# A four-stage layer kernel: padded operands in small TensorE products, and the experts' closing adds and scalings moved to GpSimd and ScalarE

### Which function is being tuned?

```python
x = x + _L0_attn_ref(_layernorm(x), ...)
x = x + _L0_ffn_ref(_layernorm(x), ...)
x = x + _L1_attn_ref(_layernorm(x), ...)
x = x + _L1_ffn_ref(_layernorm(x), ...)

# experts: routed = sum over the two chosen experts of weight * expert(x); out = routed + shared

# delta attention, H = 8 heads, key 128, value 64, one step per token
retained = jnp.einsum('bhvk,bhk->bhv', state, k_t)
rk = retained[..., None] * k_t[:, :, None, :]
vk = v_t[..., None] * k_t[:, :, None, :]
state = a4 * (state - b4 * rk) + b4 * vk
o_t = jnp.einsum('bhvk,bhk->bhv', state, q_t)

# selected attention, 16 heads of 16, 256 of 512 tokens
scores = jnp.einsum('bqhd,bkhd->bhqk', q, k) / jnp.sqrt(jnp.float32(dh))
attn = jax.nn.softmax(scores, axis=-1)
```

### Which lines change?

In the experts stage GpSimd adds the two expert rows of a batch to each other, and VectorE adds the sum to the accumulator in one instruction instead of two. The scaling of the layer norm goes from 32 VectorE instructions to 32 ScalarE ones; VectorE computes its shift. In the delta stage x5 takes 64 moving columns in place of 32 (the others' results are not read), y6 takes all 128 rows and only the 64 stationary columns whose results are used, and x6 takes all 128 rows; GpSimd zeroes the halves of X11 and Y6 that are now read, once a batch. In the select stage the score products take 32 rows of a head in place of 17; the added rows are zero in both operands.

```diff
--- before.py
+++ after.py
@@ -506,7 +506,8 @@
         keep = sb("keep", [GW, SEQ])
         stats2 = sb("stats2", [P, 2 * TT, 6])
         mv2 = sb("mv2", [P, 2 * TT, 2])
-        rstd2, vv2, tmp2 = (sb(n, [P, 2 * TT]) for n in ("rstd2", "vv2", "tmp2"))
+        vv2, tmp2 = (sb(n, [P, 2 * TT]) for n in ("vv2", "tmp2"))
+        rstd2, shift2 = (sb(n, [P, 2, 2 * TT]) for n in ("rstd2", "shift2"))
         pr = gm
         g, al = (sb(n, [P, TH, H]) for n in ("g", "al"))
         pa, zb, aa, ea = (gs[:, i * TH * H:(i + 1) * TH * H].rearrange("p (a h) -> p a h", h=H) for i in range(4))
@@ -532,7 +533,7 @@
             sem("up_ready"), sem("t1_ready"), sem("g_ready"), sem("prod_ready"), sem("sg_ready"), sem("hid_ready"))
         down_ready, acc_ready = sem("down_ready"), sem("acc_ready")
         xbTp, xbT_ready, yb_ready = sem("xbTp"), sem("xbT_ready"), sem("yb_ready")
-        added, stored = sem("added"), sem("stored")
+        paired, added, scales_ready, stored = sem("paired"), sem("added"), sem("scales_ready"), sem("stored")
         ext_set, y_loaded = sem("ext_set"), [sem(f"y_loaded{s}") for s in range(SLOTS)]
         hd_ready, hdTp, hdT_ready, pre_ready, pr_ready, prTp = (
             sem(n) for n in ("hd_ready", "hdTp", "hdT_ready", "pre_ready", "pr_ready", "prTp"))
@@ -624,7 +625,7 @@
             for b in range(SLOTS):
                 load_pairs(b)
             for b in range(BATCH):
-                sp.wait_ge(added, 2 * b + 2)
+                sp.wait_ge(added, b + 1)
                 if b + SLOTS < BATCH:
                     load_pairs(b + SLOTS)
                 sp.dma_start(tok(x_out, b), acc[:, b * TT:(b + 1) * TT, :]).then_inc(stored, 16)
@@ -661,6 +662,10 @@
                 pool.wait_ge(yb_ready, j + 1)
                 pool.indirect_dma_start(y2_d, bass.IndirectOffsetOnAxis(xb[j % XROWS][:, 0, DEST:DEST + 1].bitcast(U32), 0),
                                         yb[j % 2][:, 0, :], None).then_inc(y_stored[j % 2], 16)
+            for b in range(BATCH):
+                pool.wait_ge(y_loaded[b % SLOTS], 32 * (b // SLOTS + 1))
+                rows_y = w1[b % SLOTS]
+                pool.tensor_tensor(rows_y[:, 0, :], rows_y[:, 0, :], rows_y[:, 1, :], ALU.add).then_inc(paired, 1)
 
         @block.tensor
         def _(pe):
@@ -907,7 +912,16 @@
                     turn_block(j + 1, (j + 1) % 2)
                 up_block(j, j % SLOTS, 6, NU)
 
+            def scale_rows(i):
+                act.wait_ge(scales_ready, i + 1)
+                for t in range(2 * TT):
+                    m = act.activation(h[:, 2 * TT * i + t, 0:DIM], acc[:, 2 * TT * i + t, :], ACT.Identity,
+                                       bias=shift2[:, i % 2, t:t + 1], scale=rstd2[:, i % 2, t:t + 1])
+                m.then_inc(hd_ready, 1)
+
             def copy_turned(b):
+                if b % 2 == 0:
+                    scale_rows(b // 2)
                 act.wait_ge(hdTp, b + 1)
                 if b >= LAG + 1:
                     act.wait_ge(hdT_stored[b % (LAG + 1)], 16 * (b // (LAG + 1)))
@@ -1122,11 +1136,10 @@
             gates = Chain(dve, s6, 23)
 
             def add_pairs(b):
-                dve.wait_ge(y_loaded[b % SLOTS], 32 * (b // SLOTS + 1))
+                dve.wait_ge(paired, b + 1)
                 to = acc[:, b * TT:(b + 1) * TT, :]
-                for r in range(2):
-                    dve.tensor_tensor(to, to, w1[b % SLOTS][:, r, :].rearrange("p (t d) -> p t d", d=DIM), ALU.add).then_inc(added, 1)
-                    dve.wait_ge(added, 2 * b + r + 1)
+                dve.tensor_tensor(to, to, w1[b % SLOTS][:, 0, :].rearrange("p (t d) -> p t d", d=DIM), ALU.add).then_inc(added, 1)
+                dve.wait_ge(added, b + 1)
 
             def norm_two(i):
                 norm2.start(i)
@@ -1137,10 +1150,11 @@
                 for t in range(2 * TT):
                     norm2(dve.bn_aggr(mv2[:, t, :], stats2[:, t, :]), wait=(t == 2 * TT - 1))
                 norm2(dve.tensor_scalar(vv2[:, :], mv2[:, :, 1], LN_EPS, None, ALU.add))
-                norm2(rsqrt(dve, norm2, rstd2[:, :], vv2[:, :], tmp2[:, :]))
-                for t in range(2 * TT):
-                    m = dve.tensor_scalar(h[:, t0 + t, 0:DIM], acc[:, t0 + t, :], mv2[:, t, 0:1], rstd2[:, t:t + 1], ALU.subtract, ALU.mult)
-                m.then_inc(hd_ready, 1)
+                if i >= 2:
+                    dve.wait_ge(hd_ready, i - 1)
+                norm2(rsqrt(dve, norm2, rstd2[:, i % 2, :], vv2[:, :], tmp2[:, :]))
+                dve.scalar_tensor_tensor(out=shift2[:, i % 2, :], in0=mv2[:, :, 0], scalar=-1.0, in1=rstd2[:, i % 2, :],
+                                         op0=ALU.mult, op1=ALU.mult).then_inc(scales_ready, 1)
                 norm2.end()
 
             spread = lambda tile: tile[:, :].unsqueeze(1).broadcast_to([P, TH, H])
@@ -1276,7 +1290,7 @@
         negc, bk = scT[:, 0, :, :], scT[:, 1, :, :]
 
         names = ("loaded zeroed folded w0 w1 w2 hT_ld bg_ld ab_ld cl_ld x_ld out_st "
-                 "pj up ks qs su os gk ktp y5p x5p x11p nrow nqt y6p x6p vtp nqm gq oTp opp "
+                 "pj up ks qs su os gk ktp y5p x5p rest x11p nrow nqt y6p x6p vtp nqm gq oTp opp "
                  "cp tap u ktr dd xc xt x5 x11 x6 sq sqo oTr "
                  "cv act st vs ud od dg scl xb y5 y6 vbr pq nqr yf outr xz dvA dvB dvC dvD").split()
         s = {n: sem(n) for n in names}
@@ -1505,7 +1519,11 @@
                     if c >= 2:
                         pe.wait_ge(s["x6"], b * NC + c - 1)
                     for hd in range(H):
-                        m = pe.matmul(ps[0:HALF, 4 + c % 2, hd * Q:(hd + 1) * Q], Y5[:, c % 2, hd, :], XTd[:, c * H + hd, :],
+                        n = c * H + hd
+                        back = 1 if n == BL - 1 else 0
+                        col = hd * HALF - back * Q
+                        m = pe.matmul(ps[0:HALF, 4 + c % 2, col:col + HALF], Y5[:, c % 2, hd, :],
+                                      XTd[:, n - back:n - back + 2, :].rearrange("p a b -> p (a b)"),
                                       start=True, stop=True, skip_group_check=True)
                     m.then_inc(s["x5p"], 1)
 
@@ -1523,7 +1541,7 @@
                     if c >= 2:
                         pe.wait_ge(s["y6"], b * NC + c - 1)
                     for hd in range(H):
-                        m = pe.matmul(ps[:, 2 + c % 2, hd * HALF:(hd + 1) * HALF], DG[0:HALF, c, hd, :], X11[0:HALF, c % 2, hd, :],
+                        m = pe.matmul(ps[HALF:P, 2 + c % 2, hd * HALF:(hd + 1) * HALF], DG[:, c, hd, HALF:P], X11[:, c % 2, hd, :],
                                       start=True, stop=True, skip_group_check=True)
                     m.then_inc(s["y6p"], 1)
 
@@ -1532,7 +1550,7 @@
                     if c >= 2:
                         pe.wait_ge(s["x6"], b * NC + c - 1)
                     for hd in range(H):
-                        m = pe.matmul(ps[0:HALF, 4 + c % 2, hd * HALF:(hd + 1) * HALF], Y6[HALF:P, c % 2, hd, :], XT[HALF:P, c, hd, HALF:P],
+                        m = pe.matmul(ps[0:HALF, 4 + c % 2, hd * HALF:(hd + 1) * HALF], Y6[:, c % 2, hd, :], XT[:, c, hd, HALF:P],
                                       start=True, stop=True, skip_group_check=True)
                     m.then_inc(s["x6p"], 1)
 
@@ -1546,7 +1564,9 @@
                 next_key(b, EARLY + 1)
                 if pb is not None:
                     pe.wait_ge(s["outr"], pb + 1)
-                x11(0), x11(1), y6(0), y6(1), x6(0), x6(1)
+                x11(0), x11(1)
+                pe.wait_ge(s["rest"], 2 * b + 2)
+                y6(0), y6(1), x6(0), x6(1)
                 y5(2), y5(3)
                 next_key(b, EARLY + 2)
                 x5(2), x5(3)
@@ -1692,7 +1712,7 @@
                     act.wait_ge(s["xt"], b + 1)
                     for lo in (0, 1):
                         m = act.activation(XT[2 * lo * Q:(2 * lo + 1) * Q, c, :, (2 * lo + 1) * Q:(2 * lo + 2) * Q],
-                                           ps[lo * Q:(lo + 1) * Q, 4 + c % 2, 0:H * Q].rearrange("p (h t) -> p h t", t=Q), ACT.Copy)
+                                           heads(4 + c % 2)[lo * Q:(lo + 1) * Q, :, 0:Q], ACT.Copy)
                     m.then_inc(s["x5"], 1)
 
                 def x11(c):
@@ -1799,6 +1819,9 @@
                 if b:
                     pool.wait_ge(s["up"], (b - 1) * NC + NC)
                 pool.memset(Xc, 0.0).then_inc(s["xz"], 1)
+                pool.wait_ge(s["xc"], b + 1)
+                pool.memset(X11[HALF:P, :, :, :], 0.0).then_inc(s["rest"], 1)
+                pool.memset(Y6[0:HALF, :, :, :], 0.0).then_inc(s["rest"], 1)
 
         @block.vector
         def _(dve):
@@ -2060,7 +2083,6 @@
     PAD = 32
     QUAD = P // PAD
     NQ = H // QUAD
-    KROWS = DH + 1
     SCALE = DH ** -0.5
     ctx = ExitStack()
     own = []
@@ -2114,7 +2136,7 @@
         block = ctx.enter_context(nc.Block())
         tok = lambda x, b: x[b].rearrange("(t p) d -> p t d", p=P)
```

(2 more changed lines are left out.)

### What did one profiled run look like?

One profiled execution on the slowest core, in us unless ns is written; L12 is line 12 of the kernel. 1 busy time (PEld: TensorE's weight loads), 2 busy tenths in 40 slices (PEclk: granted clock), 3 DMA queues, 4 the chain that ended last, 5 costly groups with the idle time before them and its releaser, 6 DMA issues. The chain is left out here.

```text
span 3662.9 us, 47688 instructions
## 1 busy us (share of the span) xinstructions
PE 3098.5 (85%) x17546; PEld 2337.5 (64%) x17546; DVE 2386.8 (65%) x5793; ACT 1272.0 (35%) x2465; POOL 172.6 (5%) x165
## 2 busy tenths in 40 slices
PE   5999946898999999964889789798989888488887
PEld 2655534454899999942566667676767677355654
DVE  6787624554677777775677878686877774354442
ACT  2333201221344444422444444434344431123322
POOL 0000000006111111100000000000000000000000
PEclk8999967999999999986888889797979875678886
DMA  1000081003599989963011011111101100100000
GB/s 65 21 14 18 12 155 24 12 1 136 208 318 320 321 320 321 320 233 106 27 36 36 36 36 39 33 59 35 45 35 39 36 15 1 61 12 24 12 18 12
DMA packets 203643, 326.78 MB, mean 89 GB/s; under 512 B 37449, under 2 KB 157522, under 8 KB 202258
## 3 DMA queue, kind: packets, MB, share of 16 engines
q1 hardware_dynamic: 196930, 305.97, 25.2%
q0 software_dynamic: 6480, 17.77, 1.3%
HBM read 275.18 MB, written 48.50 MB: 88 GB/s over the span
## 5 line engine op out<-in xcount | busy, mean ns | idle before, releaser
L767 PE MATMUL ex_ps<-ex_xbT,ex_w 128*128 128x128 f32 x4544 | 530.3, 275 | 0.5 <-issue 0.5
L767 PEld LDWEIGHTS ex_ps<-ex_xbT,ex_w 128*128 128x128 f32 x4544 | 524.0, 192 | 4.3 <-issue 0.7
L1386 PE MATMUL de_ps<-de_hT,de_w 128*128 128x512 f32 x640 | 321.9, 649 | 23.7 <-DMA de_w<-in_w_kqv_dram 18.6
L896 ACT ACTIVATE ex_t<-ex_ps,ex_b 128x128 f32<-128x128 f32 x568 | 208.5, 367 | 334.7 <-PE ex_ps L767 305.8
L711 PE MATMUL ex_ps<-ex_xT,ex_w 128*128 128x512 f32 x512 | 229.8, 605 | 12.5 <-DVE ex_gl L1008 9.1
L1386 PEld LDWEIGHTS de_ps<-de_hT,de_w 128*128 128x128 f32 x640 | 126.3, 208 | 154.0 <-issue 146.4
L1008 DVE SCALAR_TENSOR_TENSOR ex_gl<-ex_ps,ex_b,ex_t 128x128 f32<-128x128 f32 (+1 forms) x316 | 123.7, 392 | 136.5 <-ACT ex_t L896 69.6
L711 PEld LDWEIGHTS ex_ps<-ex_xT,ex_w 128*128 128x128 f32 x512 | 97.7, 194 | 131.6 <-issue 114.8
L1577 PE MATMUL de_ps<-de_qx,de_kx 128*128 128x128 f32 x512 | 77.0, 316 | 98.0 <-ACT de_qx L1644 98.0
L1822 DVE SCALAR_TENSOR_TENSOR de_ya<-de_qx,de_taps,de_ya 128x512 f32<-128x512 f32 x192 | 141.4, 750 | 18.8 <-ACT de_ya L1632 14.0
L1822 DVE SCALAR_TENSOR_TENSOR de_ya<-de_kx,de_taps,de_ya 128x512 f32<-128x512 f32 x192 | 143.5, 749 | 15.4 <-ACT de_ya L1632 10.8
(11 more groups left out here) (380 smaller groups left out, 5975.0 us busy)
## 6 DMA issues: line engine op xcount, KB each, us to landing
ex_w<-in_w_all_dram SPq DMA_DIRECT2D x144, 1024.0 KB, 6.3
ex_w<-in_w_all_dram SPq DMA_DIRECT2D x72, 512.0 KB, 8.7
de_w<-in_w_kqv_dram SPq DMA_DIRECT2D x80, 256.0 KB, 3.2
de_ab<-alpha_d SPq DMA_DIRECT2D x8, 2048.0 KB, 7.1
ex_xb<-ex_xs_d SPq DMA_DIRECT2D x71, 129.0 KB
ex_xs_d<-ex_blank SPq DMA_DIRECT2D x71, 128.5 KB, 8.4
ex_w<-ex_y_d SPq DMA_DIRECT2D x16, 512.0 KB, 6.2
mx_xin<-in_x_dram SPq DMA_DIRECT2D x8, 512.0 KB, 3.9
```

The lines of the kernel that those rows point to most:

```text
L767: m = pe.matmul(ps[:, n % 4, x * BLK:(x + 1) * BLK], w[:, k, part * HID + c * P:part * HID + (c + 1) * P], xbT[sx][:, k, :], start=(k == 0 ...
L896: act.activation(t1[:, n % 2, 0:BLK], ps[:, n % 4, 0:BLK], ACT.Identity, bias=b13[s][:, 0, n:n + 1]).then_inc(t1_ready, 1)
L1386: m = pe.matmul(ps[:, n % 2, :], w[:, g % SLOTS, k, n % 2 * P:(n % 2 + 1) * P], hT[:, k, :], start=(k == 0), stop=(k == KT - 1))
```

### What were the times without the change?

| | |
|---|---|
| median of three runs | 3659.09 us (3657.68 to 3662.07) |
| the profiled execution | 3664.74 us, span 3662.9 us |
| mean granted TensorE clock | 0.866 |
| busy: TensorE matmul / weight load | 3098.5 us (85%) / 2337.5 us (64%) |
| busy: VectorE / ScalarE / GpSimd | 2386.8 us (65%) / 1272.0 us (35%) / 172.6 us (5%) |
| 1600 to 1640 us (experts' end) | VectorE busy 33.10 us, DMA share 0.87, clock 0.60 |
| delta stage, select stage | from about 1702 us, from about 3220 us |

### What did the forecast say?

In the changed stretches TensorE and VectorE were taken to alternate, with TensorE's clock deciding much. 3659 - 50 (delta) - 10 (select) - 11 (experts' end) = 3588 us, range 3530 to 3635 us.

### Did it help?

Run time went down by 3.1%.

The changed kernel takes 3539.82 us, median of four executions (3538.79 to 3562.80), against 3658.51 us before (3657.68 to 3662.07) on the same chip: ratio 0.9689, 95% interval 0.9649 to 0.9728. The forecast was 3588 us with a range of 3530 to 3635 us.

The account below looks back on a forecast made before the run.

Parts of the forecast that it names:

- The danger that the forecast named: Delta stage: 64-column products count as less work, clock falls earlier and stays low through projections, x5 costs more; about 3675 us.
- the price of y6's columns: Delta stage: y6 with 64 stationary columns priced like the transposes, 51 ns less, 64 times a batch, 3.3 us.
- the clock in the delta stage: Delta stage: with all rows filled, about half of some 6 us a batch returns, 3 us a batch over 8 batches.
- some 6 us a batch are lost: Delta stage: y5, the projection and second y6 run at the 1.2 GHz level behind half-filled y6 and x6.
- Wrong in size: the select stage: Select stage: clock at 0.50 behind the 17-row scores; 32 rows may hold it up in part, 10 us gained.
- Wrong in direction: the experts' end: Experts' end: VectorE loses some 20 us of adds and scalings; DMA rings, ScalarE and GpSimd keep half, 11 us gained.
- 50 + 10 + 11: Forecast gains in us: delta stage 50, from 8 x (3.3 + 3); select stage 10; experts' end 11.
- the case that the clock never falls: Whole kernel: 3540 us if TensorE's clock never falls; about 3620 us if it does not react.

### Why the forecast of 3588 us was 48 us too high

**Main cause of the measured outcome.** The kernel became 119 us quicker (3658.5 to 3539.8 us) because TensorE's clock no longer falls to its 1.2 GHz level behind the small products of the delta stage's inversion, and because y6 has 64 stationary columns in place of 128. The delta stage is 103.1 us shorter in the traces. The select stage adds 28.0 us, by the clock as well, and the experts' end takes 6 us back. With all of y6's 128 columns but filled rows the delta stage is 1368.3 us long, 27.2 us more than with the change (1341.1 us) and 75.9 us less than before (1444.2 us). So 27 us are the columns, and 76 us are the clock (74 us by the kernel with filled rows and nothing else of the delta stage's change, 1370.6 us). The clock's share can be found again in one batch's inversion in the trace of before, by the durations that the same products have where the clock does not fall; this is that timeline of before, with x6, the projection, x5, the second y6 and the second x6:

```profile
1986.65 3.10 PE L1535 MATMUL de_ps<-de_XT,de_PQ 64*64 64x64 f32 x32
...
1996.56 3.73 PE L1386 MATMUL de_ps<-de_hT,de_w 128*128 128x512 f32 x4
...
2000.22 2.40 PE L1508 MATMUL de_ps<-de_PQ,de_Y 128*64 128x32 f32 x32
...
2005.78 5.23 PE L1526 MATMUL de_ps<-de_PQ,de_DG 64*128 64x64 f32 x32 [0.23 <-ACT de_PQ L1700]
2010.94 3.67 PE L1535 MATMUL de_ps<-de_XT,de_PQ 64*64 64x64 f32 x32
```

Between them stood 32 y5 products of 7.09 us, which take 3.79 us after the change. After it x6 takes 2.08 us each time and the projection 1.94 us; x5 with 32 moving columns takes 2.05 us where it was put back into the changed kernel. The second y6 took 5.23 us in place of the 3.78 us of the first, which ran at the high clock. The sum for x6 twice, y5, projection, x5 and y6: 1.02 + 1.59 + 3.30 + 1.79 + 0.35 + 1.45 = 9.5 us a batch, and eight times that is 76 us. That this meets the stage's 76 us so well is partly chance: over the whole stage the same five groups of products lost 87 us of TensorE's busy time against the kernel with filled rows, 128 columns and the wider x5 (y5 alone 94.4 to 66.9 us), and not all of it lay on the path.

**What the padding did, and what it did not.** The forecast said that the clock falls because these products use 64 of 128 rows, and that filling them brings it back. Filled rows do that: with them alone in the delta stage (all 128 columns, x5 as before) the clock was 1.00 through x6 and y5, and the stage took 1370.6 us. But the time did not need them once y6 had only 64 columns. The changed kernel with 64 rows again in y6 and x6 took 3537.3 us, with a delta stage of 1341.0 us: the clock then still falls in five of eight batches, but only behind the batch's last x6, where TensorE is about to wait anyhow. The kernel before with y6's fewer columns and nothing else took 3580.4 us, a gain of 84 of the 119 us. Before, 3.78 and 3.10 us of half-filled products stood one behind the other when the clock fell; with 64 columns it is 2.05 and 2.08 us, and it stays up through y5. That the shorter stretch is what keeps it up is argued from this, not shown apart from the columns themselves. The two cures don't add: filled rows get the clock, fewer columns get most of it by themselves, though less steadily (3564 to 3597 us), and they get their 27 us on top. The danger that the forecast named, that products with 64 columns let the clock fall earlier (3675 us), did not come: with 64 columns and 64 rows the delta stage was as short as with the change.

**Right: the price of y6's columns.** I read 51 ns a product, 3.3 us a batch, from transposes with 64 stationary columns; measured were 3.4 us a batch. The 32 products take 2.05 us with 64 rows and with 128, and all weight loads of y6 in the stage 31.0 and 31.1 us. By the Trainium skill, page "TensorE: Matmul & The Clock Gate", section "LDWEIGHTS (loading the stationary operand)", the load's time goes by the columns and not by the rows; the traces agree.

**Right: x5 and x6 are not slower for their padding.** I had expected no difference. 32 x5 products take 2.08 us with 64 moving columns and 2.05 us with 32; the kernel with x5 narrow again took 3536.9 us.

**Wrong in size: the clock in the delta stage.** The step that failed is "some 6 us a batch are lost", of which half would come back, 24 us in all. The loss was 9.5 us a batch in that timeline, and 76 us came back in the stage. I had counted y5, the projection and the second y6 (3.30 + 1.79 + 1.45 = 6.5 us) and left out both x6 and x5 (2.96 us), though they stood in the same timeline; and I halved it for doubt.

**Wrong in size: the select stage.** I put 10 us; it is 28.0 us shorter. With 17 rows again, and all else as changed, the kernel took 3572.1 us and the stage 519.2 in place of 488.2 us. The score products are not slower with 32 rows, and most of the gain is behind them: in 58 us of both kernels the first scores take 112 in place of 132 ns a product (7.2 us for 64, 9.0 us for 68), and the selection's product, untouched by the change, takes 3.7 in place of 5.2 us; the clock is 0.91 in place of 0.82, and 0.86 in place of 0.77 over the whole stage. Between the kernel before and the changed one TensorE's busy time in this stage fell from 404.0 to 369.6 us, 34 us; some came back as waiting, as for VectorE's row maxima (40.2 to 47.9 us).

**Wrong in direction: the experts' end.** I expected 11 us less: VectorE loses 8 adds and 32 scalings, some 20 us, of which the DMA queues, ScalarE's scalings and GpSimd's slower first adds were to keep only half. It is 7.6 us longer, counted from the first load of the row pairs (103.3 to 110.9 us); by the start of the delta stage it is 6.1 us, since the blocks ahead of it ended 1.5 us sooner. With the scalings back on VectorE it is 2.6 us shorter than with the change, and still 5.0 us longer than before. Two things cost more than VectorE's relief brought. First, eight scalings take 4.04 us on ScalarE and took 2.67 us on VectorE before, and they stand before the transposes. Second, GpSimd's adds stop VectorE. This is the timeline of the changed kernel there:

```profile
1606.43 5.28 POOL L668 TENSOR_TENSOR ex_w<-ex_w 128x1024 f32<-128x1024 f32 x2 [0.67 <-DMA ex_w<-ex_y_d]
...
1609.42 3.38 DVE L1141 TENSOR_TENSOR ex_acc<-ex_acc,ex_w 128x1024 f32<-128x1024 f32 x1 [2.30 <-POOL ex_w L668]
...
1641.65 2.35 POOL L668 TENSOR_TENSOR ex_w<-ex_w 128x1024 f32<-128x1024 f32 x1 [5.95 <-DMA ex_w<-ex_y_d]
1641.71 2.31 DVE L68 SCALAR_TENSOR_TENSOR ex_tmp<-ex_rstd 128x8 f32<-128x8 f32 x1
1644.05 0.17 DVE L69 TENSOR_TENSOR ex_tmp<-ex_tmp,ex_vv 128x8 f32<-128x8 f32 x1
```

An instruction on 128 x 8 elements that takes 0.17 us elsewhere takes 2.31 us, to the end of GpSimd's add, and an add of 1.22 us takes 3.38 us. By the Trainium skill, page "SBUF — State Buffer", section "SBUF: two separate sides", a VectorE instruction with two inputs in SBUF and a GpSimd instruction that reads SBUF need the same pair of ports, and the one that starts first holds it for its whole length while the other is fully blocked; the trace agrees, as both VectorE instructions have two inputs there and end behind GpSimd's add.

Then the loop closes over the DMA queue. SyncE issues the load of a later row pair only behind the store of a transposed batch, and so a late start delays the later loads too. The first loads and the first such store of the kernel before:

```profile
1599.13 9.32 SPq L611 DMA_DIRECT2D ex_w<-ex_y_d  x8
...
1622.17 0.33 SPq L633 DMA_DIRECT2D hT_d<-ex_xT  x1
```

and of the changed kernel, with the load behind the store and the GpSimd add that waits for such a load:

```profile
1597.65 10.41 SPq L612 DMA_DIRECT2D ex_w<-ex_y_d  x8
...
1626.02 0.33 SPq L634 DMA_DIRECT2D hT_d<-ex_xT  x1
...
1626.40 1.38 SPq L612 DMA_DIRECT2D ex_w<-ex_y_d  x2
...
1633.36 2.35 POOL L668 TENSOR_TENSOR ex_w<-ex_w 128x1024 f32<-128x1024 f32 x1 [11.18 <-DMA ex_w<-ex_y_d]
```

The store comes 23.0 us after the first load before and 28.4 us with the change. It is no earlier with the scalings back on VectorE (28.7 us), so this delay is not cured by moving the scalings: GpSimd's slower adds stand at its start, and the scalings take 4.70 us beside them.

So VectorE's freed time had nothing to work on. That a load issued ahead of the store would turn the loss into a gain is argued, not tried, and so is what ScalarE's scalings would do without GpSimd's adds.

**Where the rest of the gain went.** TensorE's busy time in the delta stage fell by 129 us (1226.9 to 1097.5 us) and the stage by 103 us. 23 us of the difference are a longer wait for ScalarE's query activations, behind VectorE's convolutions (98.0 to 120.9 us).

**The sum.** Forecast: 50 + 10 + 11 = 71 us. By stages the traces show 103 + 28 - 6 = 125 us in the profiled executions, 119 us by the medians. The forecast also put 3540 us for the case that the clock never falls, and that this was met is luck. The other half of its 6 us a batch gives 24 us and so 3564 us, no term was named for the remaining 24 us, and the experts' end had the wrong sign in it. The measured time lies near the lower end of the range of 3530 to 3635 us because two terms of the clock were too small by 52 and 18 us and one term was 17 us too good.

### What carries over to other kernels?

Look at the granted clock not only in the stretch of the small products but in the full-sized ones behind them, which pay nearly double (7.09 in place of 3.79 us here): list the same lines with and without a fall, and take the difference of all of them for the price. Try first to make small products narrower in their stationary columns, and fill idle rows with zeros where the clock still falls: here filled rows alone kept the clock in the delta stage (3572.8 to 3578.6 us in four executions), fewer columns alone kept most of it and were quicker at best, but spread more (3564 to 3597 us in six, with the 17-row scores still in that kernel), and the zero rows cost nothing on TensorE. Before work is moved to an idle engine, ask whether its instructions stop the relieved one, and what was queued behind the work.

### What did the runs show of the hardware that was not expected?

- Products that fill 17 of the 32 rows of their group are followed by a lower clock than products that fill 32, with the same instruction lengths at the high clock (374 ns at the least in both): 0.82 and 0.91 in 58 us, and 519.2 against 488.2 us for the stage.
- The two cures of the delta stage's clock are not additive. The kernel before with only y6's columns cut spread from 3564 to 3597 us, the changed kernel with half-filled rows only from 3536.2 to 3539.5 us, and the changed kernel itself had one execution of four at 3562.8 us (mean clock 0.898 against 0.905 and 0.906 of the others). The changed kernel with 17 rows in the scores spread from 3564.6 to 3582.0 us. What makes an execution fall to a lower clock more often (x5's width, the 17-row scores, or something else) stays open.
- A GpSimd add of 2.35 us held up a VectorE instruction on 128 x 8 elements for 2.1 us.
